# First stage of a fused MetaFormer block: the normalisation's bias on GpSimd, one depthwise tap moved from TensorE to VectorE, taps of different channel tiles interleaved

## The edit

One of tile 0's three TensorE taps (tap 2) becomes a sixth VectorE tap. The multiply-add that made `nb` on VectorE is replaced by three small GpSimd multiplications, done in the step in which the scale is made, into a `nb` of two buffers. VectorE's order after the split of the block is new: taps of two tiles alternate, and the four `bn_stats` and four `bn_aggr` stand between taps. On TensorE `z(i, 0)` comes before `dw(n, 2)`. The first four taps of tile 0 and the split itself stay where they were.

```diff
-PE_TAPS = [[0, 1, 2], [0, 1], [0, 1]]
-DVE_TAPS = [[3, 4, 5, 6, 7], [2, 3, 4, 5, 6, 7], [2, 3, 4, 5, 6, 7]]
+PE_TAPS = [[0, 1], [0, 1], [0, 1]]
+DVE_TAPS = [[2, 3, 4, 5, 6, 7], [2, 3, 4, 5, 6, 7], [2, 3, 4, 5, 6, 7]]
...
-            nb = sb(p1, "nb", [128, ROWS])
+            nb = sb(p1, "nb", [128, 2, ROWS])
...
+                nc.gpsimd.memset(pw[:, 3, :], -1.0)
...
-                links = 5
+                links = 7
...
                         link(5, nc.gpsimd.tensor_tensor(t[0], t[3], pw[:, 2, :], ALU.add))
+                        link(6, nc.gpsimd.tensor_tensor(small[:, 4, :], mv[:, b.par, :, 0], pw[:, 3, :], ALU.mult))
+                        link(7, nc.gpsimd.tensor_tensor(small[:, 5, :], small[:, 4, :], t[1], ALU.mult))
                         nc.gpsimd.tensor_tensor(t[2], t[0], pw[:, 0, :], ALU.pow).then_inc(r_ok, 1)
                         pool.wait_ge(r_ok, 2 * b.val + 1)
                         nc.gpsimd.tensor_tensor(rs_all[:, bass.ds(b.val * ROWS, ROWS)], t[2], t[1], ALU.mult).then_inc(r_ok, 1)
                         pool.wait_ge(r_ok, 2 * b.val + 2)
+                        wait(pool, tn_ok, b.val - 1)
+                        nc.gpsimd.tensor_tensor(nb[:, b.par, :], small[:, 5, :], t[2], ALU.mult).then_inc(nb_ok, 1)
...
-                    if has_n:
-                        tap(n, 0, HEAD_START)
-                        for k in range(4):
-                            tap(n, 1, k)
-                    if b.within(0, NB - 1):
-                        dve.wait_ge(xt_a, 2 * b.val + 2)
-                        wait(dve, r_ok, 2 * b.val - 2)
-                        for t in range(ROWS):
-                            last = nc.vector.bn_stats(stat[:, b.par, t, :], xtok[:, b.par, t, 0:C])
-                        last.then_inc(bn_ok, 1)
-                    if has_n:
-                        for ct, k in ((1, 4), (2, 0), (1, 5), (2, 1), (2, 2)):
-                            tap(n, ct, k)
-                    if a.within(0, NB - 1):
-                        wait(dve, tn_ok, a.val)
-                        dve.wait_ge(r_ok, 2 * a.val + 2)
-                        nc.vector.scalar_tensor_tensor(out=nb[:, :], in0=mv[:, a.par, :, 0], scalar=-1.0,
-                                                       in1=rs_all[:, bass.ds(a.val * ROWS, ROWS)], op0=ALU.mult, op1=ALU.mult).then_inc(nb_ok, 1)
-                    if has_n:
-                        tap(n, 2, 3)
-                    if b.within(0, NB - 1):
-                        dve.wait_ge(bn_ok, b.val + 1)
-                        nc.vector.memset(pause[:, 0:1], 0.0)
-                        for t in range(ROWS):
-                            last = nc.vector.bn_aggr(mv[:, b.par, t, :], stat[:, b.par, t, :])
-                        last.then_inc(stats, 1)
-                    if has_n:
-                        tap(n, 2, 4)
-                        tap(n, 2, 5)
...
+                    def moments(t):
+                        if has_b:
+                            if t == 0:
+                                dve.wait_ge(xt_a, 2 * b.val + 2)
+                                wait(dve, nb_ok, b.val - 1)
+                            one = nc.vector.bn_stats(stat[:, b.par, t, :], xtok[:, b.par, t, 0:C])
+                            if t == ROWS - 1:
+                                one.then_inc(bn_ok, 1)
+
+                    def join(first, last):
+                        if has_b:
+                            if first == 0:
+                                dve.wait_ge(bn_ok, b.val + 1)
+                                nc.vector.memset(pause[:, 0:1], 0.0)
+                            for t in range(first, last):
+                                one = nc.vector.bn_aggr(mv[:, b.par, t, :], stat[:, b.par, t, :])
+                            if last == ROWS:
+                                one.then_inc(stats, 1)
+
+                    taps((0, 4), (1, 0), (0, 5), (1, 1), (1, 2))
+                    moments(0)
+                    taps((1, 3))
+                    moments(1)
+                    taps((2, 0), (1, 4), (2, 1), (1, 5))
+                    moments(2)
+                    taps((2, 2))
+                    moments(3)
+                    taps((2, 3))
+                    join(0, 2)
+                    taps((2, 4))
+                    join(2, ROWS)
+                    taps((2, 5))
...
+                    if has_i:
+                        z(i, 0)
                     if has_n:
                         dw(n, 2)
-                    if has_i:
-                        z(i, 0)
```

More of the change, by code:

```diff
@@ L149, in build @@
         ones = sb(top, "ones", [128, 128])
-        pw = sb(top, "pw", [128, 3, ROWS])
+        pw = sb(top, "pw", [128, 4, ROWS])
         pause = sb(top, "pause", [128, 2])
@@ L568, in step @@
                         for t in range(ROWS):
-                            last = nc.scalar.activation(tn[:, t, 0:C], xtok[:, a.par, t, 0:C], ACT.Identity, bias=nb[:, t:t + 1],
+                            last = nc.scalar.activation(tn[:, t, 0:C], xtok[:, a.par, t, 0:C], ACT.Identity, bias=nb[:, a.par, t:t + 1],
                                                         scale=rs_all[:, bass.ds(a.val * ROWS + t, 1)])
@@ L660, in step @@
-                    if has_n:
-                        tap(n, 2, 3)
-                    if b.within(0, NB - 1):
-                        dve.wait_ge(bn_ok, b.val + 1)
-                        nc.vector.memset(pause[:, 0:1], 0.0)
-                        for t in range(ROWS):
-                            last = nc.vector.bn_aggr(mv[:, b.par, t, :], stat[:, b.par, t, :])
-                        last.then_inc(stats, 1)
-                    if has_n:
-                        tap(n, 2, 4)
-                        tap(n, 2, 5)
+                    has_b = b.within(0, NB - 1)
@@ new lines, in taps @@
+                    def taps(*which):
+                        if has_n:
+                            for ct, k in which:
+                                tap(n, ct, k)
+                    def moments(t):
[6 more added lines that the diff above has]
+                                one.then_inc(bn_ok, 1)
```

## What the kernel has to compute

```python
x = x + conv_attention(_ln_c(x))          # _ln_c: over channels, eps 1e-6
# inside: a second normalisation over channels (eps 1e-5, weights ln_w, ln_b), then
qkv = einsum('bchw,oc->bohw', xn, w_qkv)  # 576 channels
qkv = conv3x3_depthwise(qkv, w_dw)        # nine taps a channel
q, k, v = split(qkv); q, k, v = (q * s, k * s, v * s)
q, k = q / norm(q), k / norm(k); attn = softmax(q @ k.T * temperature) per head
# out = attn @ v, projected; then layernorm over channels, and a top-2-of-4 expert layer
```

## Baseline

| | |
|---|---|
| median of 3 runs | 1994.67 us (1994.42 to 1999.99) |
| profiled execution, span | 1993.4 us |
| TensorE busy | 1838.7 us, 92% |
| VectorE busy | 1379.8 us, 69% |
| ScalarE busy | 1277.2 us, 64% |
| GpSimd busy | 1123.5 us, 56% |

### One profiled run, no edit

One profiled execution on the slowest core, in us unless ns is written; L12 is line 12 of the kernel. 1 busy time (PEld: TensorE's weight loads), 2 busy tenths in 40 slices (PEclk: granted clock), 3 DMA queues, 4 the chain that ended last, 5 costly groups with the idle time before them and its releaser, 6 DMA issues.

```text
span 1993.4 us, 36026 instructions
## 1 busy us (share of the span) xinstructions
PE 1838.7 (92%) x9782; PEld 1502.9 (75%) x9782; DVE 1379.8 (69%) x3382; ACT 1277.2 (64%) x2468; POOL 1123.5 (56%) x1079
## 2 busy tenths in 40 slices
PE   5799999999795989898999999999999999999956
PEld 3566666666564767688989989899898888888844
DVE  3789999999777474667676686776766655555532
ACT  3688888888674435465666666666667667676622
POOL 3666666666663015476767676767677676344320
PEclk9899999999896999899999999999999999999977
DMA  3453323333333798777788878788787877656569
GB/s 97 147 148 93 92 89 93 92 91 92 99 111 95 228 290 275 263 221 216 211 229 215 227 213 228 213 229 224 216 226 195 242 204 202 171 155 180 129 184 338
DMA packets 254367, 361.97 MB, mean 182 GB/s; under 512 B 27396, under 2 KB 183940, under 8 KB 254212
## 3 DMA queue, kind: packets, MB, share of 16 engines
q1 hardware_dynamic: 191556, 278.59, 46.3%
q0 software_dynamic: 50880, 60.59, 15.0%
q10 hardware_dynamic: 11776, 20.98, 3.0%
HBM read 222.76 MB, written 137.30 MB: 181 GB/s over the span
## 4 chain that ended last, share of the span: by engine, by line
PE 57%; DMA 4%; DVE 3%; POOL 2%; issue 2%; ACT 1%; SPq 1%; POOLq 0%; DVEq 0%; ACTq 0%
PE bank L1804 21%; PE bank L1820 14%; PE bank L1787 7%; PE bank L1821 6%; PE bank L1847 4%; DMA xn<-acc_scratch 3%; PE bank L1839 3%; POOL xs_scratch L1251 1%; POOL acc_scratch L1266 1%; PE bank L1869 1%; DMA acc_scratch<-yo,tix 1%; DMA xs<-xs_scratch 0%; PE bank L1872 0%; DVE hl L1758 0%; ACT L1319 0%
## 5 line engine op out<-in xcount | busy, mean ns | idle before, releaser
L1266 POOL DMA_INDIRECT acc_scratch<-yo,tix x268 | 439.0, 1638 | 304.2 <-DVE yo L1647 238.0
L1804 PE MATMUL bank<-x_all,w1b 128*128 128x512 f32 x2010 | 548.8, 402 | 1.0 <-ACT hf L1319 1.0
L1820 PE MATMUL bank<-w_hl,hh 128*128 x1608 | 495.5, 360 | 6.7 <-DVE hl L1758 5.8
L1319 ACT ACTIVATE hf<-bank,b_col 128x512 f32<-128x512 f32 x402 | 276.7, 688 | 335.5 <-PE bank L1804 335.4
L1758 DVE TENSOR_TENSOR hl<-hf,hh 128x512 fp32r<-128x512 f32 x402 | 277.2, 690 | 272.5 <-ACT hh L1322 272.3
L1821 PE MATMUL bank<-w_hl,hl 128*128 x1608 | 404.9, 252 | 0.0
L1804 PEld LDWEIGHTS bank<-x_all,w1b 128*128 128x128 f32 x2010 | 348.2, 188 | 55.1 <-ACT hf L1319 1.4
L625 DVE SCALAR_TENSOR_TENSOR bank<-zwin,wdw,bank 128x512 f32<-128x512 f32 (+2 forms) x462 | 336.3, 734 | 43.4 <-PE bank L731 34.8
L1820 PEld LDWEIGHTS bank<-w_hl,hh 128*128 128x128 f32 x1608 | 302.1, 188 | 40.9 <-issue 10.4
L1821 PEld LDWEIGHTS bank<-w_hl,hl 128*128 128x128 f32 x1608 | 306.1, 190 | 17.4
L1251 POOL DMA_INDIRECT xs_scratch<-xn,idx x256 | 262.2, 1024 | 85.1 <-issue 75.7
(11 more groups left out here) (261 smaller groups left out, 2902.3 us busy)
## 6 DMA issues: line engine op xcount, KB each, us to landing
w1b<-w1s_scratch SPq DMA_DIRECT2D x134, 768.0 KB, 5.1
xs<-xs_scratch SPq DMA_DIRECT2D x67, 522.0 KB, 6.0
xtok_scratch<-xtok SPq DMA_DIRECT2D x32, 384.0 KB, 2.7
v_scratch<-zv SPq DMA_DIRECT2D x64, 192.0 KB
vc_scratch<-yo ACTq DMA_DIRECT2D x64, 192.0 KB, 4.5
vd<-vc_scratch SPq DMA_DIRECT2D x64, 192.0 KB
xtok<-xtok_scratch SPq DMA_DIRECT2D x32, 384.0 KB, 7.3
acc_scratch<-x SPq DMA_DIRECT2D x32, 384.0 KB, 5.5
```

Source lines behind the costliest of these rows:

```text
L1266: nc.gpsimd.indirect_dma_start(acc_dram, bass.IndirectOffsetOnAxis(ap=tix[:, J % 4, t:t + 1], axis=0), yo[:, J % YN, t, :], None, compute_ ...
L1319: nc.scalar.activation(hf[:, k % 3, :], lb[k % 2][:, :], ACT.Gelu, bias=b1_col[:, bass.ds(exp_of[J] * CH + k, 1)]).then_inc(gelu, 1)
L1804: last = nc.tensor.matmul(lb[k % 2][:, :], w[:, q, :], v[:, J % 2, :], start=(i == 0), stop=(i == 4))
L1820: nc.tensor.matmul(yb[t][:, 0:2 * C], hh[:, k % 3, cols], w, start=(k == 0), stop=False, skip_group_check=True)
```

## Timing with the edit

The kernel now needs 1.2% less time.

| | before | after |
|---|---|---|
| median | 1995.17 us (1994.42 to 1999.99, 4 runs) | 1972.01 us (1967.77 to 1974.30, 4 runs) |
| ratio after / before, of the means | | 0.9876, 95% interval 0.9857 to 0.9896 |
| profiled execution, span | 1993.4 us | 1972.5 us |
| steady first-stage step | 16.78 us | 15.94 us |
| end of the first stage (the norms' reduction starts) | 619.15 us | 592.29 us |

The kernel is faster by 1.2%. A steady step is the mean distance between the starts of the split `xl_a` on VectorE, over 21 steps in the stage's middle: (478.75 - 126.33) / 21 before, (455.20 - 120.55) / 21 after. The granted TensorE clock was 1.00, the 2.4 GHz level, from 150 to 450 us in both, so it has no part in the difference.

What follows compares the result with a forecast made beforehand. The prediction took a loop between TensorE and VectorE to bound the first-stage step; 0.7 us saved in about 28 of 33 steps makes 20 us, counted as 19 us, giving 1976 us, range 1967 to 1987.

Steps and rivals of the forecast that it cites:

- the loop is the limit, not an engine's work: First-stage step: a loop between TensorE and VectorE, not one engine's work, sets its 16.79 us: 4.5 us VectorE, 12.3 us TensorE.
- The size of the tap: Tile 0's products on TensorE: three taps took 2.17 us, so moving one shortens the loop by 0.72 us.
- the forecast 16.1 us: First-stage step after the change: 16.79 us, shortened by one TensorE tap of 0.72 us, becomes about 16.1 us.
- VectorE has room for the tap: VectorE's step: 16.3 us, less 1.2 for the bias, plus about 0.7 for the tap, less interleaving savings: about 15.3 us.
- the swap on TensorE is neutral: Third tile's product swapped with the first projection: loop's sum unchanged; its first tap comes about when the product is ready.
- The way to the other side: Bias's 1.2 us wait on GpSimd falls on other VectorE operations: VectorE needs about 17.0 us a step, 2001 us; slower given 0.05.
- The sum: Whole kernel: 0.7 us in about 28 of 33 steps, 20 us; 19 us counted because the other steps give less; 1976 us.

## Review

### Why the prediction was right

**What it said.** 1976 us, range 1967 to 1987; measured 1972.01 us. The main cause of the measured gain is the one it named. A steady step of the first stage is set by a loop of two engines: tile 0's diagonal products on TensorE, four dependent taps and the split on VectorE (4.4 us), then TensorE from its transposes to the next tile 0's products. One product less in that loop took the step from 16.78 to 15.94 us. With that one tap put back on TensorE and all the rest of the change left in place, the step was 16.77 us again and the time 1993.50 us (0.9986 of before, interval 0.9976 to 0.9996).

**That the loop is the limit, not an engine's work.** Shown from both sides. In that same kernel, with all of the change but the moved tap, VectorE stood idle 1.9 us a step against 0.4 us before, and the step did not move. With its fourth tap moved from ahead of the split to behind it, and no work removed anywhere, the step fell to 16.31 us; TensorE was then busy without a gap. The prediction read this from two idle times, 0.49 us of VectorE for TensorE and 0.47 us of TensorE for VectorE, in the same step: when each of two engines waits for the other, neither is the limit by itself.

**The size of the tap.** It took a third of three products' 2.17 us, 0.72 us. But the 2.17 us end at the start of the next row, and 0.41 us of the products' time lie in that row: three products take 2.58 us, 0.86 us each, and two take 1.73 us. The step fell by 0.84 us. This mis-sized term, a stretch that was too short, is why the step became 15.94 us and not the forecast 16.1 us. The kernel before already showed the right price: two products of tile 1 took 1.72 us there.

**That VectorE has room for the tap.** It was reckoned at 15.3 us of work a step; it waits about 0.5 us in 15.94 us, so it has about 15.4 us. This room was a condition and not a by-product: the tap moved with nothing else changed gave 16.61 us a step and 1992.94 us (0.9989 of before, interval 0.998 to 0.9999), with VectorE busy without a pause. The bias off VectorE is worth 0.2 us a step in the final kernel (16.14 us with it back), and VectorE's old order costs 0.1 us (16.04 us).

**That the swap on TensorE is neutral.** This was said of the sum of the loop only, and it is true of the sum. But the prediction gave the swap no part in the gain, and in the new kernel the gain hangs on it: with the swap alone undone the kernel took 1999.21 us, with a step of 16.84 us, more than before. Tile 0's last tap comes third behind the split in VectorE's new order, and the third tile's products, which use tile 0's bank, stood where TensorE would lose 0.81 us waiting for it inside the loop. The prediction looked at when that tile's first tap needs the products, not at what the products themselves wait for. In VectorE's old order, where the last tap comes second, less hangs on the swap: tap and swap together, with nothing else changed, gave 16.28 us a step and 1982.22 us, against 16.61 us and 1992.94 us for the tap alone. No run leaves out the swap while the tap stays on TensorE, so what the swap does by itself is not shown. That the forecast came out right although it missed this is luck of a kind: the change as a whole contains the swap.

**The way to the other side.** It held that the bias's 1.2 us were waiting for something GpSimd holds, and that the wait would fall on other VectorE work. The first half is right: moved to a pause of GpSimd the same instruction took 0.156 us instead of 1.279 us. The second did not come: the neighbouring taps keep 0.75 us beside a working GpSimd.

**The sum.** It counted 0.7 us in 28 steps less a little for the ends, 19 us. The first stage in fact ended 26.9 us earlier: 17.8 us in the 21 steady steps and 9.1 us at the two ends, more than was allowed for. The medians differ by 23.2 us. The profiled execution gave 6.0 us back behind the stage: half of it is 3.0 us more waiting of TensorE for one load (40.1 against 37.1 us), and TensorE's busy time there was 2.3 us longer. Eleven other kernels with other first stages spread over 1372.6 to 1378.8 us there, against 1374.2 us before and 1380.2 us after, so this stays without a cause. Part of the nearness of 1976 to 1972 us is thus two misses of opposite sign: a stage that gained more than forecast, and a rest of the program that took some of it back.

### What to carry to other kernels

When two engines wait for each other once in every step, look for the loop through both: moving work out of it, or only behind the point where the other engine is released, pays until one engine is full or until the moved work is waited for at another place. A tap moved behind the split gave 0.46 us a step in the kernel with three products and cost 0.15 us in the final one (15.92 to 16.07 us), where its tile then ended too late. So ask of every piece that is moved which buffer or bank comes free later for it, and put other work where that is waited for: with the swap of two pieces of TensorE's work the final kernel gains 23 us, with the swap alone undone nothing. The further tap moved behind the split, with the third tile's products and ScalarE's normalisation placed to suit, gave 1959.31 us, 0.9817 of before (interval 0.9794 to 0.9841).

The start of the next row is not the end of the work before it. Compare the next row's distance to its successor with that of its like before a price is taken from a stretch.

### What the runs showed of the hardware

A VectorE instruction with two SBUF operands and four columns took 1.28 us when a GpSimd add of 128x512 had started 0.03 us ahead of it, 0.87 us when the add had started 0.44 us ahead, and 0.75 us when it had started 0.57 us ahead, and in all three it ended within 0.03 us of the add. When GpSimd was idle it took 0.156 us. The profile books this as busy time, not as a wait. Multiply-adds with one operand in PSUM are not held up: 0.75 us in both cases.

A product with a diagonal matrix of 128x128 and 512 columns took 0.86 us on TensorE at a granted clock of 1.00. Of a group of them, 0.41 us was booked in the row behind it, whether the group had three products (2.17 us to the next start) or two (1.32 us).
